# Tile transposes by DMA instead of TensorE, and a new order of the weight loads

### What does this kernel compute?

```python
x = x + attn(layernorm(x))          # per core: x is (4096, 1024)
x = x + ffn(layernorm(x))

def attn(x):                        # 16 heads of 64
    q, k, v = heads(x @ W_qkv.T)
    q = exp(-0.5 * q * q); k = exp(-0.5 * k * k)
    kv = einsum('nd,ne->de', k, v)  # per head, over all tokens
    z = 1 / (q @ k.sum(tokens) + 1e-6)
    return (q @ kv * z) @ W_proj.T + b_proj

def ffn(x):                         # blocks of 32 along the width
    xd = quantise_fp6(x)            # scale by the block's largest, round to an fp6 grid
    wd = quantise_fp6(weight)
    return xd @ wd.T + bias
```

### What does the change do?

Normalised tiles from the sixth on (n > HEAD) and all quantised tiles are transposed by a DMA that SyncE issues, from SBUF straight into lnT or ln_tm; the TensorE transposes and ScalarE evictions of these tiles are gone. The first five normalised tiles, the quantised weights and the merged matrix are still transposed by TensorE. ln_tm has four buffers in place of three (three in place of two for the quantised tiles). The K weights come in three pieces and V in two, each of which waits for one more of the first x tiles; the Q and projection weights come in two pieces each, spaced by three tiles. The loads of x for the second stage are issued one step of the loop later.

```diff
@@ sync_program
+        for n in range(4):
+            load(n, xs1(n), n)
         for n in range(NT):
-            if n >= 4:
-                e.wait_ge(nrm, n - 3)
-            load(n, xs1(n), n % 4)
-            j, r = divmod(n - 6, 3)
+            e.wait_ge(nrm, n + 1)
+            if n > HEAD:
+                e.dma_start_transpose(
+                    out=lnT[:].rearrange("p (c i) -> p c i", c=8)[:, :, 128 * n:128 * (n + 1)],
+                    in_=lns(n)).then_inc(ltr[n % 4], 16)
+            if n + 4 < NT:
+                load(n + 4, xs1(n + 4), n % 4)
+            else:
+                load(n - 28, xs2(n - 28), n % 4)
+            j, r = divmod(n - 5, 3)
             if r == 0 and 0 <= j < 8:
...
-        for n in range(NT):
-            e.wait_ge(rs2, n + 1)
-            e.dma_start(out=out_d[128 * n:128 * (n + 1), :], in_=xs2(n)).then_inc(sto[n % 8], 16)
-            if n + 8 < NT:
-                e.wait_ge(sto[n % 8], 16 * (n // 8 + 1))
-                load(n + 8, xs2(n + 8), n % 8)
+        for n in range(1, NT + 3):
+            if n <= NT:
+                if n >= 4:
+                    e.wait_ge(fmm, 2 * (n - 3))
+                e.wait_ge(xq, n)
+                e.dma_start_transpose(out=xdT(n - 1).rearrange("p (c i) -> p c i", c=8),
+                                      in_=xds(n - 1)).then_inc(xtr[(n - 1) % 3], 16)
+            if 2 <= n < NT + 2:
+                e.wait_ge(rs2, n - 1)
+                e.dma_start(out=out_d[128 * (n - 2):128 * (n - 1), :],
+                            in_=xs2(n - 2)).then_inc(sto[(n - 2) % 8], 16)
+            if n >= 3 and n + 5 < NT:
+                e.wait_ge(sto[(n - 3) % 8], 16 * ((n - 3) // 8 + 1))
+                load(n + 5, xs2(n + 5), (n + 5) % 8)
@@ tensor_program
         def ffn(n, g):
             if g == 0:
-                e.wait_ge(tev, use_no[("q", n)] + 1)
+                e.wait_ge(xtr[n % 3], 16 * (n // 3 + 1))
...
+        e.wait_ge(wk_s[0], 16)
         for n in range(HEAD):
             e.wait_ge(tev, n + 1)
-            if n == 0:
-                e.wait_ge(wk_s[0], 16)
-            kv_group("k", 0, n)
+            kv_group("k", 0, n, range(4))
         e.wait_ge(wk_s[1], 16)
+        for n in range(HEAD):
+            kv_group("k", 0, n, range(4, 8))
+        e.wait_ge(wk_s[2], 16)
...
         for n in range(HEAD, NT):
-            e.wait_ge(tev, use_no[("x", n)] + 1)
+            if n == HEAD:
+                e.wait_ge(tev, use_no[("x", n)] + 1)
+            else:
+                e.wait_ge(ltr[n % 4], ln_moved(n))
             kv_group("k", 0, n)
-            if n + 1 < NT:
-                tr_ln(n + 1)
             kv_group("k", 1, n)
...
             if i < 64:
                 den(i)
-            if n >= 2:
-                e.wait_ge(xq, n - 1)
-                transposes(xds(n - 2), ("q", n - 2))
@@ scalar_program
             k_half(0, n)
-            if n + 1 < NT:
-                evict_ln(n + 1)
             k_half(1, n)
...
-            if n >= 2:
-                if n >= 4:
-                    e.wait_ge(fmm, 2 * (n - 3))
-                evict(("q", n - 2), xdT(n - 2).rearrange("p (c i) -> p c i", c=8))
@@ gpsimd_program
+        e.dma_start(out=wk[:, 0:2048], in_=wk_d[:, 0, 0:2048]).then_inc(wk_s[0], 16)
+        e.wait_ge(xld[0], 16)
+        e.dma_start(out=wk[:, 2048:4096], in_=wk_d[:, 0, 2048:4096]).then_inc(wk_s[1], 16)
+        e.wait_ge(xld[1], 16)
+        e.dma_start(out=wk[:, 4096:8192], in_=wk_d[:, 1, :]).then_inc(wk_s[2], 16)
         e.wait_ge(xld[2], 16)
-        load_half(wk, wk_d, 0, wk_s[0])
-        load_half(wk, wk_d, 1, wk_s[1])
-        load_half(wv, wv_d, 0, wv_s[0])
-        load_half(wv, wv_d, 1, wv_s[1])
-        e.wait_ge(nrm, 12)
-        e.dma_start(out=wq[:].rearrange("p (c o) -> p c o", c=8), in_=wq_d[:, :, :]).then_inc(wq_s, 16)
-        e.dma_start(out=wpv.rearrange("p (c o) -> p c o", c=8), in_=wp_d[:, :, :]).then_inc(wp_s, 16)
+        e.dma_start(out=wv[:, 0:4096], in_=wv_d[:, 0, :]).then_inc(wv_s[0], 16)
+        e.wait_ge(xld[3], 16)
+        e.dma_start(out=wv[:, 4096:8192], in_=wv_d[:, 1, :]).then_inc(wv_s[1], 16)
+        for h in range(2):
+            e.wait_ge(nrm, 11 + 3 * h)
+            e.dma_start(out=wq[:, 4096 * h:4096 * (h + 1)].rearrange("p (c o) -> p c o", c=4),
+                        in_=wq_d[:, 4 * h:4 * h + 4, :]).then_inc(wq_s[h], 16)
+        for h in range(2):
+            e.wait_ge(nrm, 17 + 3 * h)
+            e.dma_start(out=wpv[:, 4096 * h:4096 * (h + 1)].rearrange("p (c o) -> p c o", c=4),
+                        in_=wp_d[:, 4 * h:4 * h + 4, :]).then_inc(wp_s[h], 16)
```

More of the change, by code:

```diff
@@ L48, in build_nc @@
     xr = sbt("xr", [128, 8 * D], F32)
-    ln_tm = sbt("ln_tm", [128, 3 * D], BF16)
+    ln_tm = sbt("ln_tm", [128, 4 * D], BF16)
     kt = sbt("kt", [128, 4 * D], BF16)
@@ L89, in build_nc @@
     xld = [sem("xld%d" % i) for i in range(8)]
-    wk_s = [sem("wk0_s"), sem("wk1_s")]
+    wk_s = [sem("wk0_s"), sem("wk1_s"), sem("wk2_s")]
     wv_s = [sem("wv0_s"), sem("wv1_s")]
-    wq_s = sem("wq_s")
-    wp_s = sem("wp_s")
+    wq_s = [sem("wq0_s"), sem("wq1_s")]
+    wp_s = [sem("wp0_s"), sem("wp1_s")]
     wf_s = [sem("wf0_s"), sem("wf1_s")]
@@ L100, in build_nc @@
     tev = sem("tev")
+    ltr = [sem("ltr%d" % i) for i in range(4)]
     kmm = sem("kmm")
@@ L125, in build_nc @@
     fmm = sem("fmm")
+    xtr = [sem("xtr%d" % i) for i in range(3)]
     rs2 = sem("rs2")
@@ L143, in lns, with xdT @@
     def lns(n):
+        return ln_tm[:, (n % 4) * D:(n % 4 + 1) * D]
+    def xdT(n):
         return ln_tm[:, (n % 3) * D:(n % 3 + 1) * D]
-    def xdT(n):
-        return ln_tm[:, (n % 2) * D:(n % 2 + 1) * D]
     def kts(n):
@@ L180, in lnT_tile, with ln_moved @@
         return lnT[:, c * NTOK + n * 128:c * NTOK + (n + 1) * 128]
+    def ln_moved(n):
+        return 16 * ((n - HEAD - 1) // 4 + 1)
     def w_cols(w, c, o, width=512):
@@ L199, in build_nc @@
     uses = [("x", n) for n in range(HEAD + 1)]
-    for n in range(HEAD, NT):
-        if n + 1 < NT:
-            uses.append(("x", n + 1))
-        if n > WF0 and (n - 1 - WF0) % WFS == 0 and (n - 1 - WF0) // WFS < 8:
-            uses.append(("w", (n - 1 - WF0) // WFS))
+    uses += [("w", j) for j in range(8)]
     uses.append(("kv", 0))
-    uses += [("q", n) for n in range(NT)]
     use_no = {u: i for i, u in enumerate(uses)}
@@ L225, in sync_program @@
                 e.dma_start(out=l2s(j), in_=wf_d[128 * j:128 * (j + 1), :]).then_inc(wf_s[j % 2], 16)
-        for n in range(4):
-            e.wait_ge(nrm, 29 + n)
-            load(n, xs2(n), n)
         e.wait_ge(kvm, NT)
@@ L254, in tr_ln, with kv_group @@
             transposes(lns(n), ("x", n))
-        def kv_group(kind, h, n):
+        def kv_group(kind, h, n, cs=range(8)):
             i = group_no[(kind, h, n)]
@@ L261, in kv_group @@
                 e.wait_ge(ksq if prev == "k" else vcp, count(prev, i - 4))
-            for c in range(8):
+            for c in cs:
                 m = e.matmul(mm[i % 4], lnT_tile(c, n), w_half(w, c, h),
                              start=(c == 0), stop=(c == 7))
-            m.then_inc(done, 1)
+            if 7 in cs:
+                m.then_inc(done, 1)
         def kv_acc(n):
@@ L363, in tensor_program @@
             kv_group("v", 1, n)
-        e.wait_ge(wq_s, 16)
+        e.wait_ge(wq_s[0], 16)
+        e.wait_ge(wq_s[1], 16)
         q_chunk(0)
@@ L376, in tensor_program @@
         e.wait_ge(ksd, 1)
-        e.wait_ge(wp_s, 16)
+        e.wait_ge(wp_s[0], 16)
+        e.wait_ge(wp_s[1], 16)
         e.wait_ge(tev, use_no[("kv", 0)] + 1)
@@ L437, in norm1 @@
             e.wait_ge(rst, n + 1)
-            if n >= 3:
-                e.wait_ge(ttr, use_no[("x", n - 3)] + 1)
+            if 4 <= n <= HEAD + 4:
+                e.wait_ge(ttr, use_no[("x", n - 4)] + 1)
+            elif n > HEAD + 4:
+                e.wait_ge(ltr[n % 4], ln_moved(n - 4))
             e.tensor_scalar(lns(n), xs1(n), mv[:, 2 * q:2 * q + 1], rstd[:, q:q + 1],
@@ L548, in vector_program @@
                 if n >= 3:
-                    e.wait_ge(ttr, use_no[("q", n - 3)] + 1)
+                    e.wait_ge(xtr[n % 3], 16 * (n // 3))
                 quant(l2s(n - 1), xds(n - 1), xq)
@@ L673, in gpsimd_program @@
                allow_small_or_imprecise_dtypes=True).then_inc(iot, 1)
-        def load_half(dst, src, h, done):
-            e.dma_start(out=dst[:, 4096 * h:4096 * (h + 1)], in_=src[:, h, :]).then_inc(done, 16)
-        e.wait_ge(xld[2], 16)
-        load_half(wk, wk_d, 0, wk_s[0])
-        load_half(wk, wk_d, 1, wk_s[1])
-        load_half(wv, wv_d, 0, wv_s[0])
-        load_half(wv, wv_d, 1, wv_s[1])
-        e.wait_ge(nrm, 12)
-        e.dma_start(out=wq[:].rearrange("p (c o) -> p c o", c=8), in_=wq_d[:, :, :]).then_inc(wq_s, 16)
-        e.dma_start(out=wpv.rearrange("p (c o) -> p c o", c=8), in_=wp_d[:, :, :]).then_inc(wp_s, 16)
+        e.dma_start(out=wk[:, 0:2048], in_=wk_d[:, 0, 0:2048]).then_inc(wk_s[0], 16)
```

(4 more changed lines are left out.)

### Where does the old version spend its time?

One profiled execution on the slowest core, in us unless ns is written; L12 is line 12 of the kernel. 1 busy time (PEld: TensorE's weight loads), 2 busy tenths in 40 slices (PEclk: granted clock), 3 DMA queues, 4 the chain that ended last, 5 costly groups with the idle time before them and its releaser, 6 DMA issues.

```text
span 701.1 us, 11098 instructions; the slowest of 8 cores (690.7 to 701.1 us)
## 1 busy us (share of the span) xinstructions
PE 637.5 (91%) x3480; PEld 305.8 (44%) x3480; DVE 447.4 (64%) x681; ACT 384.4 (55%) x658; POOL 155.3 (22%) x75
## 2 busy tenths in 40 slices
PE   1699999889999999978799999999999999999756
PEld 1245545445445445433344444444444444444322
DVE  5133464654665665353777777787877777778774
ACT  3333444354444445487767667676666666765321
POOL 1000000000000000050444444444444434443321
PEclk9999999999999999999999999999999999999997
DMA  6990109923302321012022222222222231311102
GB/s 167 190 242 32 61 1 203 182 97 121 122 27 94 132 81 61 24 68 90 1 90 91 91 91 90 91 93 89 96 85 102 80 115 66 121 61 60 61 35 86
DMA packets 16185, 64.68 MB, mean 92 GB/s; under 512 B 1792, under 2 KB 1792, under 8 KB 15360
## 3 DMA queue, kind: packets, MB, share of 16 engines
q1 hardware_dynamic: 15264, 55.58, 22.5%
q0 software_dynamic: 864, 8.39, 7.6%
HBM read 55.57 MB, written 16.78 MB: 103 GB/s over the span
## 4 chain that ended last, share of the span: by engine, by line
PE 70%; DMA 11%; DVE 7%; DVEq 3%; ACT 3%; issue 3%; ACTq 3%; POOL 0%; SPq 0%; POOLq 0%
PE ffp L326 14%; PE mm L284 14%; PE att L316 13%; PE mm L263 11%; PE att L263 11%; DMA xr<-x 6%; DMA wv_sb<-wv 5%; PE tr L249 4%; PE kvp L293 2%; DVE y L458 2%; DVE am L452 2%; DVEq L525 2%; ACTq L589 1%; PE ffp L271 1%; DVE xdb L460 1%
## 5 line engine op out<-in xcount | busy, mean ns | idle before, releaser
L691 POOL TENSOR_TENSOR xr<-xr,kt 128x1024 f32<-128x1024 f32 x32 | 75.5, 2362 | 329.5 <-DMA kt<-bffn 194.9
L326 PE MATMUL ffp<-wd_sb,ln_tm 128*128 128x512 bf16 x512 | 118.8, 386 | 11.2 <-ACT ln_tm L570 11.2
L316 PE MATMUL att<-wk_sb,wv_sb 128*128 128x512 bf16 x512 | 122.3, 382 | 4.7 <-DVE xr L521 2.8
L263 PE MATMUL mm<-wk_sb,lnT 128*128 128x512 bf16 x480 | 116.3, 388 | 8.1 <-DMA wk_sb<-wk 5.5
L284 PE MATMUL mm<-lnT,wq_sb 128*128 128x512 bf16 x512 | 116.0, 379 | 0.0
L263 PE MATMUL att<-wv_sb,lnT 128*128 128x512 bf16 x480 | 109.7, 379 | 0.0
L447 DVE CAST vt<-att 128x512 bf16<-128x512 f32 x60 | 41.5, 691 | 102.5 <-PE att L263 102.5
L695 POOL TENSOR_TENSOR xr<-xr,kt 128x1024 f32<-128x1024 f32 x32 | 75.6, 2363 | 99.3 <-DVE wv_sb L509 75.2
L326 PEld LDWEIGHTS ffp<-wd_sb,ln_tm 128*128 128x128 bf16 x512 | 48.8, 99 | 72.5 <-issue 17.7
L284 PEld LDWEIGHTS mm<-lnT,wq_sb 128*128 128x128 bf16 x512 | 50.0, 98 | 59.5
L316 PEld LDWEIGHTS att<-wk_sb,wv_sb 128*128 128x128 bf16 x512 | 48.8, 98 | 59.3 <-issue 7.7
(11 more groups left out here) (70 smaller groups left out, 671.8 us busy)
## 6 DMA issues: line engine op xcount, KB each, us to landing
xr<-x SPq DMA_DIRECT2D x64, 512.0 KB, 4.2
out<-xr SPq DMA_DIRECT2D x32, 512.0 KB, 2.6
l<-wf SPq DMA_DIRECT2D x8, 512.0 KB, 5.0
wk_sb<-wk POOLq DMA_DIRECT2D x2, 1024.0 KB, 17.4
wv_sb<-wv POOLq DMA_DIRECT2D x2, 1024.0 KB, 32.4
wq_sb<-wq POOLq DMA_DIRECT2D x1, 2048.0 KB, 22.0
xr<-wp POOLq DMA_DIRECT2D x1, 2048.0 KB, 35.3
kt<-bproj SPq DMA_DIRECT2D x1, 512.0 KB, 4.1
```

The costliest lines, as they stand in the source:

```text
L263: m = e.matmul(mm[i % 4], lnT_tile(c, n), w_half(w, c, h), start=(c == 0), stop=(c == 7))
L316: m = e.matmul(mm[2 + g], qs(8 * st + c)[:, (n % 4) * 128:(n % 4 + 1) * 128], w_half(wk, c, g), start=(c == 0), stop=(c == 7))
L326: m = e.matmul(kvp[g], xdT(n)[:, 128 * c:128 * (c + 1)], w_cols(wd, c, 512 * g), start=(c == 0), stop=(c == 7))
L691: e.tensor_tensor(xs2(n), xs2(n), bp_bc, ALU.add).then_inc(xb, 1)
```

### How long did it take before?

| what | value |
|---|---|
| time, median of 3 | 701.09 us |
| profiled execution's own time | 702.65 us |
| span of its slowest core | 701.1 us |
| busy TensorE / VectorE / ScalarE / GpSimd | 91% / 64% / 55% / 22% |
| share of TensorE in the chain that ended last | 70% (DMA 11%) |
| period of a tile, first stage / second stage | 7.8 us / 11.4 to 11.5 us |
| first matmul on K weights starts | 24.95 us |
| second half of the V weights has landed | 48.8 us |
| x tile of 512 KB, issue to landing, median | 4.2 us |
| HBM traffic over the span | 103 GB/s |

### What was predicted before the run?

The prediction took TensorE to bound the kernel wherever the change acts, and weight traffic to bound the start. Its terms gave 701 - 26 - 2 - 4 - 3 = 666 us; with 3 us kept back it said 669 us, range 656 to 706.

### What happened to the run time?

The kernel now needs 3.6% less time.

The changed kernel takes 677.51 us (median; the kernel before 702.33 us on the same chips): ratio 0.9637, 95% interval 0.9600 to 0.9674. One of its four executions, at 776.9 us, had one half of the chip at a lower clock and is left out of the ratio; the median of the other three is 677.27 us. The profiled execution took 677.76 us, its slowest core 676.1 us, 25.0 us less than the core profiled before.

A forecast was written before the change was run, and what follows sets the result against it.

The forecast's parts named there:

- The 3 us kept back: Whole kernel: 3 us of the summed gain held in reserve for new waits on DMA.
- 59 tiles at 0.44 us, 26 us: Both stages: 27 normalised and 32 quantised tiles' transposes leave TensorE, 0.44 us each, 26 us less.
- The eviction also leaves ScalarE, about 2 us: Second stage: without the eviction on ScalarE the denominator matmuls come forward, about 2 us less over 32 tiles.
- The K pieces begin 9 us earlier, a gain of 4 us: Start, taken as bound by weight traffic: K pieces begin about 9 us earlier, 4 us less.
- The burst of weights is spread, 3 us: Between 130 and 160 us: spreading the Q and projection weights' burst, which idles TensorE 3.5 us, saves 3 us.
- The slack seems enough: Both stages: DMA transposes land in time, with 13 us of slack for quantised tiles, about 7.8 us for normalised ones.
- The way to the slower side that the forecast named: First stage: DMA transposes exceed the 7.8 us period; at 11 us, 27 tiles add 86 us; slower by over 1%: 0.16.

### Why was the prediction right, and where its terms were not?

The forecast was 669 us (656 to 706) with faster as the likely outcome; 677.51 us were measured, inside the range, on the forecast side. The main cause of the measured gain is the one that it named: 59 transposes of tiles have left TensorE, which sets the pace of both stages. With those of the first stage put back alone the kernel took 685.52 us (8.0 us more), with those of the second stage alone 694.49 us (17.0 us more); together 25.0 us, and the whole change brought 24.8 us.

What the new order of the weights is worth depends on where the transposes are. Beside TensorE's transposes it comes to about nothing by this sum: a loss of 5.6 us at the start against 4.6 us saved further on (a difference, no run has it alone). Beside the DMA transposes it is worth 13.5 us: with them, but with all weights loaded as in the kernel before, the kernel took 691.05 us, only 9.7 us less than the kernel before (700.78 us beside it). So the gain of 24.8 us needs both: the transposes off TensorE, and the later weights spaced.

The number stayed in the range although one term had the wrong sign, and that is in part luck. The forecast gain was 32 us (26 + 2 + 4 + 3, less 3 kept back), 7 us more than was measured. The start alone was 9.6 us off (4 us of gain forecast, 5.6 us of loss measured), and the transposes with their evictions were put 3 us too high (28 us forecast, 25.0 us measured). The 3 us kept back and the spaced loads (4.6 us for 3 us) covered part of this. It was also not in the forecast that the spacing would decide whether the DMA transposes pay in full.

- **"59 tiles at 0.44 us, 26 us."** Too large by itself; it comes out near the measured 25.0 us only together with the eviction below. In the first stage 11.9 us of work left TensorE, but in every third tile it then waits for VectorE, which quantises a weight piece there (9.2 us of waits for 6.1): 8.0 us were gained. In the second stage 0.44 us a tile over 24 steady tiles are 11 us, where 32 tiles, 14 us, had been counted. That its period fell by 0.74 us (11.53 to 10.79 us) is more than the transposes' own time.
- **"The eviction also leaves ScalarE, about 2 us."** The mechanism is what the traces show, the size was too small: 0.74 - 0.44 = 0.30 us a tile, 7 us over 24 steady tiles. In the kernel before, the eviction stood in ScalarE's queue ahead of the logarithm that the second denominator matmul needs, and this matmul came 2.01 us after the start of the projection; now it comes 1.73 us after it, which is 0.28 of the 0.30 us. No run put back the eviction by itself. At the end of the kernel about 2 us were given back against the kernel with TensorE's transposes in the second stage, since the last tile waits 3.33 us for its DMA where it waited 1.37 us for ScalarE.
- **"The K pieces begin 9 us earlier, a gain of 4 us."** This step failed, in its sign. The DMA was busier as forecast (0.88 for 0.61 in the first 15 us), but what it carried sooner was not what the work waited for. The K and V pieces were now in flight beside the first x tiles. The fifth x tile took 19.26 us from issue to landing among them, and VectorE and ScalarE both take it up in their programs before they finish the fourth, so the first K matmul moved from 24.95 to 32.60 us. With the old order of the first weights the kernel took 671.87 us, 5.6 us less. With the new order kept, and both engines made to finish the tiles at hand first, it took 669.44 us, 8.1 us less; with only VectorE made to, 676.89 us, nothing. Even the 669.44 us are only 2.4 us better than the old order, and the first K matmul starts at 24.65 us there, hardly earlier than the 24.95 us of the kernel before: the weights begin 9 us sooner, but the x tiles come later.
- **"The burst of weights is spread, 3 us."** Of the right kind, and far too small as a part of this change. In the kernel before, the burst cost a stall of 2.6 us and matmuls at the lower clock (8 of them 3.56 us in place of 1.89); with TensorE's transposes in place and the loads spaced, the first stage's main loop was 4.6 us shorter, which agrees. With DMA transposes the same burst costs 19.2 us: with the first weights in their old order, the kernel took 671.87 us with the spacing and 691.05 us without it.
- **"The slack seems enough"** held only by that spacing. A transpose lands in 2.8 to 3.1 us against a slack of 7.8 and 13 us, but during a burst its issue alone took 11.9 us and its landing 26.2 us, and TensorE waited 19.0 us for it. The way to the slower side that the forecast named, a transpose that takes longer than a tile's period behind weight pieces, is real: it happened to two tiles, not to 27.

The packets of the DMA queues show what a transposed byte costs. The hardware queue took 22.5% of 701.1 us before and 38.3% of 676.1 us after, 157.7 and 258.9 us of all 16 engines: 101.2 us for 59 tiles of 256 KB, 1.7 us each, or 153 GB/s. The untransposed traffic of the kernel before went at 55.58 MB in 157.7 us, 352 GB/s. The 1.7 us are a difference of whole kernels and hold also what the queue's other packets lost: by the same reckoning a tile cost 1.6 us where only the 32 quantised tiles went by DMA, and 2.3 us where only the 27 normalised ones did. The Trainium skill, page "Advanced Engine Details and Errata", section "X-Bar Transpose (TRN2)", says that DMA transposes are as fast as regular DMAs and expects 350 to 400 GB/s. The traces of this case disagree, by a factor of 2.3 per byte, and the measurement decides; here DMA had room for it (share 0.44 between 400 and 600 us, 0.26 before).

That loads of x slow down when weight pieces are beside them is what the traces show: 19.26 us for a tile that lands in 4.3 us by the median, and with only the old order of the K and V weights put back VectorE had the same tile 13.3 us sooner (15.96 for 29.26 us). By the Trainium skill, page "DMA: Bandwidth & Descriptors", section "Queues, rings and completion order", each DMA engine takes turns between the queues that have work, a packet at a time; the late x tiles agree with that, but no run here isolates the taking of turns.

### What carries over to other kernels?

Moving TensorE's transposes to DMA pays where TensorE sets the pace, and what it pays is read from each stage: the transposes' own time, plus what their evictions held up, less the waits that TensorE then runs into. Before loads are brought forward, ask which transfer the first useful work waits for, and in what order each engine's program takes up the arrivals: an engine that asks for the next tile before it finishes this one turns a late load into a stall of everything. A DMA transpose that the work needs soon must not share its time with a burst of large loads; space them, and look at the issue on the queue's engine as well as at the landing.

### What did the runs show of the hardware that was not expected?

- Issuing a 128x1024 bf16 transpose took SyncE 1.22 us as a rule, but 11.90 and 12.25 us with 4 MB of weights (as bf16) being loaded, so that the plain loads behind it in the queue were held up too. With the K and V weights in their old order the first such issue, while the second half of V was still coming, took 6.05 us.
- Such a transpose cost 1.7 us of all 16 DMA engines for 256 KB by the difference of the two kernels, 153 GB/s, against 352 GB/s for the untransposed traffic of the kernel before; the packets under 512 B rose from 1,792 to 64,144.
- The granted clock fell to 0.87 and 0.79 of full speed (two 30 us windows from 100 us) around the wait of 18.99 us; in the kernel before it was 0.94 after a wait of 2.63 us, and 1.00 in the same stretch of the changed kernel, where the longest wait was 1.3 us.
